# A feed-forward of experts with plain fp32 products, two weight sets, plain scatters and shared groups at both ends

### What does this kernel compute?

```python
x = x + attention(layernorm(x), ctx, ctx, itok)          # 4 x 512 x 512, 8 heads of 64
xt = layernorm(x).reshape(2048, 512)
scores = sigmoid(xt @ gate_w.T)                          # 8 experts
top_scores, top_idx = top_k(scores, 2)
top_scores = top_scores / (sum(top_scores) + 1e-20) * 2.5
h = einsum('td,edh->eth', xt, w1);  u = einsum('td,edh->eth', xt, w3)      # H = 352
y = einsum('eth,ehd->etd', silu(h) * u, w2)
routed = einsum('etd,te->td', y, combine)                # combine: top_scores at top_idx
shared = silu(xt @ sw1) * (xt @ sw3) @ sw2
x = x + routed + shared
```

### What does the change do?

Products take fp32 operands as they are, so that no tile has halves. There are two sets of fp32 weights; a set is loaded again once the product that read it is done. The slot table is made on TensorE by products with one-hot rows (32 products of 138 columns, summed in PSUM) instead of by indirect DMAs. Each routed output row is scattered to a row of its own in a DRAM buffer `ys` (plain writes, four output tiles); at the end both rows of each token are read back, added on GpSimd, and added to `x1` on VectorE, and `x1` is stored. The order of groups is 5 shared, 23 routed, 3 shared.

```diff
-    w_hi, w_lo = weights["hi"], weights["lo"]
-    x_hi = [sb(f"x_hi{b}", [P, KC, GROUP], F32R) for b in range(2)]
-    x_lo = [sb(f"x_lo{b}", [P, KC, GROUP], F32R) for b in range(2)]
+    weights.append([sb(f"w{n}_1", [P, c, f]) for n, c, f in ((1, KC, H), (3, KC, H), (2, MH, L))])
...
-    y_sb = [sb(f"y_sb{j}", [P, L]) for j in range(2)]
+    y_sb = [[sb(f"y_sb{p}{j}", [P, L]) for j in range(2)] for p in range(2)]
...
+        def load_upper(k, p, w1, w3):
+            if at_least(k, 2):
+                sp.wait_ge(S["hu_ready"], 3 * (k + (NA - 2)))
+                sp.sem_inc(S["sp_passed"], 1)
+            load_part(sp, weights[p], 0, w1, upper_landed[p])
+            load_part(sp, weights[p], 1, w3, upper_landed[p])
...
+        sp.wait_ge(y_stored[0], 32 * ((NX + 1) // 2))
+        sp.wait_ge(y_stored[1], 32 * (NX // 2))
+        for t in range(NZ):
+            load_both(t)
+        for t in range(NT):
+            sp.wait_ge(S["combined"], t + 1)
+            if t + NZ < NT:
+                load_both(t + NZ)
+            if t >= 2 * NA:
+                sp.wait_ge(S["y_taken"], 2 * NX + t + 1)
+            store(t)
...
-        for i in range(NT):
-            for j in range(2):
-                nc.gpsimd.indirect_dma_start(
-                    slot_table, bass.IndirectOffsetOnAxis(ap=dest[:, j, i:i + 1], axis=0), entry[:, i, j, :],
-                    None).then_inc(S["table_filled"], 16)
...
                 nc.gpsimd.indirect_dma_start(
-                    out, bass.IndirectOffsetOnAxis(ap=slots_out[p][:, j, 0:1], axis=0), y_sb[j][:, :], None,
-                    compute_op=ALU.add).then_inc(S["add_done"], 16)
+                    ys, bass.IndirectOffsetOnAxis(ap=slots_out[p][:, j, 0:1], axis=0), y_sb[p][j][:, :],
+                    None).then_inc(y_stored[p], 16)
...
+        for t in range(NT):
+            pool.wait_ge(both_landed[t % NZ], 16 * (t // NZ + 1))
+            nc.gpsimd.tensor_tensor(both[t % NZ][:, 0, :], both[t % NZ][:, 0, :], both[t % NZ][:, 1, :],
+                                    ALU.add).then_inc(S["both_summed"], 1)
...
+        for s in range(-NA, 2):
+            step(s, s % 2, s // 2)
+        with eng.Fori(1, (NX - 3) // 2) as k:
+            for p in range(2):
+                step(k * 2 + p, p, k)
+        for s in range(NX - 3, NX + NS - NA):
+            step(s, s % 2, s // 2)
...
                     for c in range(KC):
-                        nc.tensor.matmul(acc, hi[:, c, cols], x_hi[b][:, c, :], start=c == 0, stop=False)
-                        nc.tensor.matmul(acc, hi[:, c, cols], x_lo[b][:, c, :], start=False, stop=False)
-                        last = nc.tensor.matmul(acc, lo[:, c, cols], x_hi[b][:, c, :], start=False, stop=c == KC - 1)
+                        last = nc.tensor.matmul(ps_h[m][0:HR[m], part, :], w[part][:, c, cols], x[:, c, :], start=c == 0,
+                                                stop=c == KC - 1)
...
-                    nc.tensor.matmul(ps_y[j][:, :], g_hi[0:r, m, tokens], hi[0:r, m, :], start=m == 0, stop=False)
-                    nc.tensor.matmul(ps_y[j][:, :], g_hi[0:r, m, tokens], lo[0:r, m, :], start=False, stop=False)
-                    last = nc.tensor.matmul(ps_y[j][:, :], g_lo[0:r, m, tokens], hi[0:r, m, :], start=False,
-                                            stop=m == MH - 1)
+                    last = nc.tensor.matmul(ps_y[j][:, :], g[x_set(p)][0:r, m, bass.ts(j, P)], w[0:r, m, :], start=m == 0,
+                                            stop=m == MH - 1)
...
+        def fill_table(parts):
+            for n in parts:
+                pe.wait_ge(S["row_made"], n + 1)
+                pe.wait_ge(S["spot_made"], n + 1)
+                for k in range(CH):
+                    last = nc.tensor.matmul(slot_sums, row_at[n % NB][:, k, :],
+                                            entry_at[n % NB][:, k, :, :].rearrange("p v g -> p (v g)"),
+                                            start=n == 0 and k == 0, stop=n == NC - 1 and k == CH - 1)
+                last.then_inc(S["entries_placed"], 1)
```

More of the change, by code:

```diff
@@ L56, in part_sum, with load_part @@
     return 32 if part == 2 else 16
-def load_part(sp, weights, part, w, landed):
-    f = weights["f"][part]
+def load_part(sp, tiles, part, w, landed):
+    f = tiles[part]
     if part < 2:
@@ L284, in _ @@
         for n, w in enumerate((dram["sw1"], dram["sw3"], dram["sw2"])):
-            load_part(sp, weights, n, w, w_landed[n])
+            load_part(sp, weights[0], n, w, w_landed)
         for t in range(NT - 4, NT):
@@ L747, in experts_block @@
     NX = 2 * T // GROUP + E - 1
+    NA = dims["shared_first"]
+    LAST = NS + NX - 1
     KC = L // P
@@ L750, in experts_block @@
     HR = [min(P, H - m * P) for m in range(MH)]
-    assert NS == 8 and NX % 2 == 1 and KC == 4 and MH == 3 and E == 8
+    CH = 4
+    NC = 2 * NT // CH
+    assert NS == 8 and NX % 2 == 1 and KC == 4 and MH == 3 and E == 8 and 4 <= NA < NS and NC == 8
     def sb(name, shape, dt=F32):
@@ L813, in experts_block @@
     group_e = sb("group_e", [1, NX + 1], I32)
-    table = sb("table", [P, 2 * NX, 2], U32)
+    iota_r = sb("iota_r", [P, P])
+    iota_s = sb("iota_s", [P, 2 * NX])
+    pad_src = sb("pad_src", [P, 2 * NX])
+    pad_dst = sb("pad_dst", [P, 2 * NX])
+    row_f = sb("row_f", [P, 2, NT])
+    slot_g = sb("slot_g", [P, 2 * NT])
+    slot_r = sb("slot_r", [P, 2 * NT])
+    weight_f = sb("weight_f", [P, 2, NT])
+    entry = sb("entry", [P, 2 * NT, 3], F32R)
+    slot_row = sb("slot_row", [P, 2 * NX])
+    slot_free = sb("slot_free", [P, 2 * NX])
+    slot_src = sb("slot_src", [P, 2 * NX])
+    slot_pad = sb("slot_pad", [P, 2, 2 * NX])
+    slot_w = sb("slot_w", [P, 2 * NX])
+    src_table = sb("src_table", [P, 2 * NX], U32)
+    dst_table = sb("dst_table", [P, 2 * NX, 2], U32)
+    NB = 6
+    entry_at = [sb(f"entry_at{n}", [P, CH, 3, 2 * NX], F32R) for n in range(NB)]
+    row_at = [sb(f"row_at{n}", [P, CH, P], F32R) for n in range(NB)]
+    place_at = [y_sb[j // 2][j % 2][:, 0:CH * 2 * NX].rearrange("p (k g) -> p k g", g=2 * NX) for j in range(4)]
     ps_h = [ps(f"ps_h{m}", [P, 2, GROUP]) for m in range(MH)]
@@ L827, in experts_block @@
     blocks_landed = [sem(f"blocks_landed{p}") for p in range(2)]
-    w_landed = [S["w1_landed"], S["w3_landed"], S["w2_landed"]]
-    out, xn, slot_table = dram["out"], dram["xn"], dram["slots"]
+    y_stored = [sem(f"y_stored{p}") for p in range(2)]
+    both_landed = [sem(f"both_landed{z}") for z in range(NZ)]
+    upper_landed = [sem(f"upper{p}_landed") for p in range(2)]
+    lower_landed = [sem(f"lower{p}_landed") for p in range(2)]
+    out, xn, ys = dram["out"], dram["xn"], dram["ys"]
+    ys_pairs = ys[0:2 * T].rearrange("(j t p) l -> p t j l", j=2, p=P)
     block = ctx.enter_context(nc.Block("experts"))
-    LAST = NS + NX - 1
     def at_least(v, bound):
@@ L844, in at_most, with routed @@
         return not isinstance(v, int) or v <= bound
[L846 to L861, removed]
+    def routed(s):
+        return not isinstance(s, int) or 0 <= s < NX
@@ L863, in _, with shared_group @@
+    def shared_group(s):
+        return NA + s if s < 0 else NA + s - NX
     @block.sync
     def _(sp):
[L865 to L877, removed]
@@ L879, in store, with load_lower @@
-        def store(t):
-            sp.wait_ge(S["y_taken"], t + 1)
-            sp.dma_start(out[bass.ts(t, P), :], x1[:, t, :]).then_inc(S["out_stored"], 16)
+        def load_upper(k, p, w1, w3):
[4 more added lines that the diff above has]
+            load_part(sp, weights[p], 1, w3, upper_landed[p])
+        def load_lower(k, p, w2):
+            if at_least(k, 2):
+                sp.wait_ge(S["y_ready"], 2 * (k + (NA - 2)))
+                sp.sem_inc(S["sp_passed"], 1)
+            load_part(sp, weights[p], 2, w2, lower_landed[p])
@@ L883, in spread, with expert, upper, lower @@
+        def expert(s):
+            return sp.value_load(group_e[0:1, bass.ds(s, 1)], min_val=0, max_val=E - 1)
+        def upper(s, p):
+            e = expert(s)
+            load_upper(s + 1, p, dram["w1"][e], dram["w3"][e])
+        def lower(s, p):
+            load_lower(s + 1, p, dram["w2"][expert(s)])
         def spread(s, h, p):
             sp.wait_ge(x_landed[p], 32 * (h + 1))
+            if not isinstance(s, int):
+                sp.sem_inc(S["sp_passed"], 1)
             if at_least(s, 2):
@@ L893, in spread, with load_both, store @@
                 spread_blocks(sp, x_blocks[p][:, j], x_rows[:, 2 * p + j, :], blocks_landed[p])
-        with sp.Fori(0, NS - 2) as t:
-            store(t)
+        def load_both(t):
+            sp.dma_start(both[t % NZ], ys_pairs[:, t]).then_inc(both_landed[t % NZ], 16)
+        def store(t):
+            sp.dma_start(out[bass.ts(t, P), :], x1[:, t, :]).then_inc(S["out_stored"], 16)
         sp.wait_ge(S["group_made"], 1)
-        load_group(0, (0, 1, 2))
-        for t in range(NS - 2, 2 * NS - 4):
-            store(t)
+        upper(0, 1)
```

(186 more changed lines are left out.)

305 lines of the change are left out of this document (126 added, 179 removed).

### Where does the old version spend its time?

How to read it: one execution, slowest core, us unless ns; L and a number is a source line. 1 busy time by engine, 2 the same in 40 slices (tenths; PEclk the granted TensorE clock), 3 DMA queues, 4 the chain that set the end, 5 groups by cost and what they waited for, 6 DMA issues and landing times. The chain is left out here.

```text
span 759.4 us, 13102 instructions
## 1 busy us (share of the span) xinstructions
PE 664.7 (88%) x3612; PEld 533.4 (70%) x3612; DVE 540.3 (71%) x881; ACT 388.9 (51%) x564; POOL 380.7 (50%) x442
## 2 busy tenths in 40 slices
PE   3699999999999799999899889977898987998690
PEld 2466666666666179999789778867788877887580
DVE  5488999999999665535587767667786766867550
ACT  3577878878878521111254645435544454443430
POOL 5467877877776310774304545434445434444231
PEclk9799999999999979999999999998999999999896
DMA  7373344444345210362678777896778787788643
GB/s 204 101 220 108 118 135 129 124 131 132 124 132 176 84 3 28 74 140 61 181 247 264 217 205 218 235 306 206 218 217 245 225 269 224 218 220 271 152 81 41
DMA packets 90012, 126.88 MB, mean 167 GB/s; under 512 B 11864, under 2 KB 51960, under 8 KB 89984
## 3 DMA queue, kind: packets, MB, share of 16 engines
q1 hardware_dynamic: 78432, 102.29, 42.7%
q0 software_dynamic: 11552, 24.25, 15.8%
HBM read 89.19 MB, written 21.05 MB: 145 GB/s over the span
## 5 line engine op out<-in xcount | busy, mean ns | idle before, releaser
L1249 PE MATMUL ps_h<-x_hi,w_hi 128*128 128x256 f32 x744 | 217.9, 293 | 41.9 <-DVE x_lo L1082 41.8
L1250 PE MATMUL ps_h<-x_lo,w_hi 128*128 128x256 f32 x744 | 215.8, 290 | 0.0
L1251 PE MATMUL ps_h<-x_hi,w_lo 128*128 128x256 f32 x744 | 215.1, 289 | 0.0
L973 POOL DMA_INDIRECT out_dram<-y_sb,slots_out x46 | 95.7, 2081 | 168.8 <-DMA out_dram<-y_sb,slots_out 114.2
L1249 PEld LDWEIGHTS ps_h<-x_hi,w_hi 128*128 128x128 f32 x744 | 140.6, 189 | 47.0 <-issue 33.1
L1250 PEld LDWEIGHTS ps_h<-x_lo,w_hi 128*128 128x128 f32 x744 | 140.5, 189 | 1.2
L1251 PEld LDWEIGHTS ps_h<-x_hi,w_lo 128*128 128x128 f32 x744 | 141.0, 190 | 0.0
L683 PE MATMUL ps_o<-probs,v_t 128*128 128x512 f32 x256 | 120.3, 594 | 0.0
L1026 ACT ACTIVATE y_sb<-ps_y,slots_out 128x512 f32<-128x512 f32 x46 | 31.6, 688 | 133.0 <-DMA out_dram<-y_sb,slots_out 107.6
L524 DVE TENSOR_REDUCE qmax<-ps_max 128x2 fp32r<-128x1024 f32 x64 | 78.3, 1224 | 17.0 <-PE ps_max L639 14.7
L1264 PE MATMUL ps_y<-w_hi,g_hi 128*128 128x512 f32 x186 | 77.2, 415 | 6.9 <-DVE w_lo L90 5.5
(11 more groups left out here) (124 smaller groups left out, 1110.4 us busy)
## 6 DMA issues: line engine op xcount, KB each, us to landing
w_f<-in_L_ffn_w_dram SPq DMA_DIRECT2D x46, 704.0 KB, 7.2
w_f<-in_L_ffn_w_dram SPq DMA_DIRECT2D x23, 512.0 KB, 4.5
xt<-x_rows SPq DMA_DIRECT2D x184, 64.0 KB
xd<-in_x_dram SPq DMA_DIRECT2D x64, 128.0 KB, 2.6
kd<-in_ctx_dram SPq DMA_DIRECT2D x64, 128.0 KB, 2.6
w_f<-in_L_ffn_w_dram SPq DMA_DIRECT2D x23, 192.0 KB, 5.1
k_rows<-in_ctx_dram SPq DMA_DIRECT2D x64, 64.0 KB, 2.0
x<-in_x_dram SPq DMA_DIRECT2D x2, 2048.0 KB, 11.0
```

The lines of the kernel that those rows point to most:

```text
L973: nc.gpsimd.indirect_dma_start(out, bass.IndirectOffsetOnAxis(ap=slots_out[p][:, j, 0:1], axis=0), y_sb[j][:, :], None, compute_op=ALU.add ...
L1249: nc.tensor.matmul(acc, hi[:, c, cols], x_hi[b][:, c, :], start=c == 0, stop=False)
L1250: nc.tensor.matmul(acc, hi[:, c, cols], x_lo[b][:, c, :], start=False, stop=False)
L1251: last = nc.tensor.matmul(acc, lo[:, c, cols], x_hi[b][:, c, :], start=False, stop=c == KC - 1)
```

### How fast was the old version?

| | |
|---|---|
| median of 3 runs | 755.56 us |
| the profiled execution, its own time | 761.12 us |
| its span in the profile | 759.4 us |
| PE busy | 664.7 us (88%), 3612 records |
| weight loads (PEld) busy | 533.4 us (70%) |
| DVE busy | 540.3 us (71%) |
| ACT busy | 388.9 us (51%) |
| POOL busy | 380.7 us (50%) |
| DMA | 126.88 MB, mean 167 GB/s |

### What happened to the run time?

Run time went up by 2.0%.

The changed kernel takes 770.25 us (median of 4 runs, 768.74 to 771.15) against 754.38 us (4 runs, 752.17 to 762.22) on the same chip: the ratio is 1.0205, with a 95% interval of 1.0164 to 1.0246. It is 15.9 us slower; that it is slower is clear, whether by more than 2% is not. The forecast of 761 us was missed by 9 us, and 770.25 lies inside the stated 745 to 783 us. Ratios and ranges in this document leave out two of the 18 timed runs of the kernel before, 763.89 and 766.46 us, which were in a slower state of the chip with a lower granted clock; the medians of a set are of all its runs.

What follows compares the result with a forecast made beforehand. TensorE was taken to set the end, at 15.5 us a group in plain fp32. Products +11, table products and lower clock +5, and the end -11 made about +5 us: 761 us, 745 to 783 in 8 of 10 cases.

Steps and rivals of the forecast that it cites:

- The pace of the products: Feed-forward on TensorE: a group takes 15.5 us in plain fp32, 31 groups 480 us, 11 us more than before.
- 3 us for the slot table's products: Feed-forward on TensorE: the products that fill the slot table add about 3 us.
- 2 us for a stretch at the lower clock: After the router's logits: a short stretch at the lower clock, as before, costs about 2 us.
- 14.9 us, from the 100 us with most records: Routed stage before the change: 604 records in 100 us make 14.9 us a group, over 1 us lost to waits.
- No new wait: Routing table: five shared groups, 77 us, are time for it to be ready, so no wait for it.
- late weights and 793 us: Routed groups: late reloads of two weight sets cost 1 us each; with a 15 us tail, 32 us more, 793 us.
- The end: After the last product: only two additions and a store remain, about 6 us, 11 us less than before.
- three shared groups, 46 us: Behind the last scatter: three shared groups, 46 us, run while the 16 tiles are read back, added and stored.
- The sum: Whole kernel: +11 +5 -11, about +5 us, some given back at the attention's end; 761 us predicted.
- The +5 us: Whole kernel: net change from products +11, table products and lower clock +5, and the end -11.
- The start: Attention's end, before the feed-forward: losing weight splits there gives back some of the +5 us, with no size stated.

### Why the prediction of little change came out as 2% slower

**Main cause, shown.** TensorE sets the pace of the feed-forward, and a plain fp32 product costs it more than three fp32r products. A group of 256 tokens takes 15.5 us with plain fp32 and 12.6 us with three fp32r products at full clock. With only the products swapped in the old kernel, all splits and scatter-adds kept, it took 768.8 us, 1.4% over the old kernel in its set (0.5 to 2.4%); the full change took 770.3 us, 2.05% over it (1.6 to 2.5%): the arithmetic alone brings the loss, as far as the spread of the old kernel lets one tell. With the full change but three fp32r products of fixed tiles in place of each plain one, it took 683.2 us, against 756.0 us of the old kernel beside it. So the plain products cost some 87 us (683 to 770), and 73 us is what the change would gain with fp32r products whose halves cost nothing; a kernel that has to make them was not built on it. The loss fell on the eight shared groups, which had run without a wait at 12.6 us and now take 15.5, 23 us in all. The 23 routed groups, which had lost 3.2 us each to waits for the splits and to the lower clock and so took 15.8 us, now take 15.5 us. The engine is busy 100 of 100 us at full clock, and its products still take 485 us where they took 469 us with some 54 us lost at waits and 21 us at the lower clock.

The Trainium skill, page "FP8 and Floating Point Precision", section "TensorE Precision Notes", says that true fp32 makes 4 passes through the array, and fp32 at reduced precision reads the four bytes and truncates. The traces agree on the 4: 512 columns in 0.86 us are 4.0 cycles a column at 2.4 GHz. Whether fp32r is that reduced mode no run shows. By passes alone, with one for an fp32r product, three against four would be 11.6 to 15.5 us, an estimate from that page's 4; the measured 12.6 us is higher, as an fp32r product of 256 columns starts every 0.12 us and not every 0.107.

**The pace of the products was right.** Its cause was named too: the prediction said that this price, and nothing taken off other engines, would set the groups' time. It took a product's price from the attention's plain fp32 products, 0.43 us for each recorded half, and got 480 us for 31 groups, 3 us for the slot table's products and 2 us for a stretch at the lower clock: 485 us. Measured: 485.3 us. Inside it two errors cancel: the table's products were 5 us, and no stretch at the lower clock followed the logits. It read the routed groups of before as 14.9 us, from the 100 us with most records; over the stage they took 15.8 us. That reading is in no term of the sum.

**No new wait appeared, as said.** The weights of two sets, reloaded only once their product was done, never came late, and the slot table was ready in time: PE waited for neither. With a single fp32r product in place of each plain one a routed group takes 11.1 us, so the loads had some 4.4 us to spare. The forecast danger, late weights and 793 us, was far off.

**The end was mis-sized.** The prediction said that only two additions and a store, 6 us, would remain behind the last product, 11 us less than before. It was 14.3 us, 3 us less than before. It took three shared groups, 46 us, as time enough for the reads. The first read went out 38.8 us before the last product's end, but most of the delay came from what the prediction left out, the order in which buffers come free: six buffers, each given back by an addition that stands at a fixed place among VectorE's work, and 6 of 16 tiles left for the last group. The last read went out 1.7 us before the last product ended. With the additions moved up, so that 2 tiles were left for the last group, the end took 10.2 us and the kernel 766.3 us. Of the 8 us missed, that order was 4, by one trace of each kernel; about 1 us was a store and additions priced too low (7.1 us measured, 6 said); the other 3 us pass while the DMA engines are full (share 1.03, 397 GB/s), and whether an earlier order would save them was not tried.

**The sum was put on the wrong base.** This step failed too, and is worth 5.6 us. The +5 us was a difference of spans: the trace of before, 759.4 us, against a built-up 764 us for after. It was then added to the median of 755.6 us, giving 761 us, though the traced execution had itself taken 761.1 us. The built-up span of 764 us, with the 1.7 us between a span and its time, would have said 766 us. The spread matters here: the changed kernel's four runs lie within 2.4 us (768.7 to 771.2), four of the old one, with its waits and clock changes, within 10 us (752.2 to 762.2), so that one execution of the old one says little of its median. Of the measured 15.9 us, 7.6 us are the difference of the two spans, 6.7 us the profiled execution of before over its median, and 1.5 us the changed kernel's median over its profiled one. Against the forecast's 760.6 us before rounding, the end added 8.0 us, the base 5.6 and the changed kernel's median over its profile 1.5, and the early start took back 5.5. That the miss was no larger than 9.6 us is in part luck.

**The start gave a little, unsized.** The prediction said that some time is given back where the attention's end loses weight splits, and put no number to it. The first product came at 267.4 us in place of 272.9. The idle time before the logits fell from 4.4 to 3.1 us in every run without the weight splits in the attention's end; that 1.3 us is the change's. Another 3.0 us is the clock's: the eight products of the logits took 6.56 us in the profiled execution of before, at the 1.2 GHz level, and 3.59 us at full clock in that of the changed kernel. That is luck: they took 5.29 us in a second profile of the old kernel and again in the changed one with the additions moved up, and the feed-forward started at 269.5 and 269.3 us there.

### What carries over to other kernels?

Before work is taken off other engines, price the engine that sets the end in its new form, stage by stage: here 322 us of vector and scalar work went away, and the time was decided by 15.5 us a group against 12.6 us in the stage that had no waits and 15.8 us in the one that had them. Add a built-up time to nothing but its own base: if it is built from a trace, compare it with that trace, and take more than one execution of a kernel whose waits and clock make its runs differ by 10 us. Where buffers are recycled by operations at fixed places in an engine's order, the tail has to be laid out read by read; time enough in total doesn't help.

### What did the runs show of the hardware?

- The clock's price in this kernel: after one wait of 3.55 us products of 256 columns started 0.21 us apart for 3.3 us, the 1.2 GHz level, and then 0.12 us; after another of 3.19 us only the first step was longer. Over the old kernel's feed-forward the slow steps came to some 21 us beside 54 us at waits; they went away with the waits. In the run with a single product, PE was busy 152 of 260 us and the granted clock was 0.75. The Trainium skill, page "TensorE: Matmul & The Clock Gate", section "HAM oscillation — how this bites in real kernels", describes a kernel that waits for data between bursts of products and starts each burst at the lower clock; the traces agree for some of the waits and not for all, as the two above show.
- fp32r isn't quite at one cycle a column: 0.12 us for 256 columns and 0.23 us for 512, against 0.107 and 0.213 us for one cycle a column at 2.4 GHz, while plain fp32 has its 4 cycles a column almost exactly (0.43 us for half a product of 512).
- The DMA engines moved 331 GB/s over 260 us of the one-product run, gathers and scatters among it, and 294 GB/s with three products; the 242 GB/s at a share of 0.78 in the changed kernel were no limit.
